# Cross-attention and experts: mask matrix with a batch per partition, kv input by DMA, odd quarters scaled on ScalarE, and a new order on every engine

**Trace summary.** How to read it: one execution, slowest core, us unless ns; L and a number is a source line. 1 busy time by engine, 2 the same in 40 slices (tenths; PEclk the granted TensorE clock), 3 DMA queues, 4 the chain that set the end, 5 groups by cost and what they waited for, 6 DMA issues and landing times.

```text
span 1906.0 us, 51539 instructions
## 1 busy us (share of the span) xinstructions
PE 1795.5 (94%) x14762; PEld 1335.8 (70%) x14762; DVE 1699.3 (89%) x7655; ACT 1476.4 (77%) x4486; POOL 1279.3 (67%) x2139
## 2 busy tenths in 40 slices
PE   5999999599999999999999999999999999999962
PEld 3777777477777777777777777777777777777731
DVE  4888888326999999999999999999999999999997
ACT  3888888477888887888888888878888888888742
POOL 3122221246788888888888888888888888888763
PEclk8999999799999999999999999999999999999975
DMA  4222222000010000111011111011111111110000
GB/s 115 55 56 57 58 58 55 20 6 20 24 26 24 24 22 21 33 27 31 24 28 29 31 26 28 25 27 28 26 27 29 29 26 27 25 30 22 22 23 18
DMA packets 121182, 61.01 MB, mean 32 GB/s; under 512 B 73201, under 2 KB 112497, under 8 KB 120901
## 3 DMA queue, kind: packets, MB, share of 16 engines
q1 hardware_dynamic: 79942, 29.93, 6.1%
q0 software_dynamic: 40960, 27.78, 6.0%
HBM read 227.03 MB, written 4.19 MB: 121 GB/s over the span
## 4 chain that ended last, share of the span: by engine, by line
PE 76%; DVE 2%; issue 1%; ACT 1%; POOL 1%; DMA 0%; SPq 0%; DVEq 0%; POOLq 0%; ACTq 0%
PE bank L848 15%; PE bank L832 13%; PE bank L884 12%; PE bank L875 12%; PE bank L866 11%; PE bank L858 6%; PE bank L843 3%; PE bank L910 1%; PE bank L893 1%; PE bank L815 1%; PE bank L901 1%; DVE bank L1392 1%; PE bank L819 0%; POOL rows L1152 0%; DVE bank L1436 0%
## 5 line engine op out<-in xcount | busy, mean ns | idle before, releaser
L1152 POOL DMA_INDIRECT rows<-in_table,index x512 | 534.6, 1044 | 146.9 <-issue 143.8
L1010 ACT ACTIVATE xprobs<-bank,ntop 128x128 f32<-128x128 f32 x1024 | 357.4, 361 | 0.6 <-DVE ntop L1193 0.6
L1139 POOL TENSOR_TENSOR xprobs<-xprobs,xinv 128x512 f32<-128x512 f32 x256 | 265.9, 1039 | 104.0 <-DVE xinv L1201 97.2
L832 PEld LDWEIGHTS bank<-kv_t,fold_a 128*128 128x128 f32 x2048 | 261.7, 194 | 81.8 <-issue 77.6
L848 PE MATMUL bank<-kv_t,xq_t 128*128 128x128 f32 x2048 | 298.2, 289 | 0.0
L884 PE MATMUL bank<-fold_g,ex_t 128*128 128x512 f32 x512 | 275.8, 621 | 17.0 <-DVE row_hit L1276 11.0
L832 PE MATMUL bank<-kv_t,fold_a 128*128 128x128 f32 x2048 | 278.6, 280 | 2.0 <-ACT xq_t L1000 1.6
L848 PEld LDWEIGHTS bank<-kv_t,xq_t 128*128 128x128 f32 x2048 | 249.3, 192 | 30.9 <-issue 0.4
L866 PE MATMUL bank<-xprobs_t,kv 128*128 128x512 f32 x512 | 263.1, 596 | 0.0
L1392 DVE SCALAR_TENSOR_TENSOR bank<-rows,lin_g,bank 128x256 f32<-128x256 f32 x512 | 245.7, 480 | 0.5
L1019 ACT ACTIVATE xprobs_t<-bank 128x512 f32<-128x512 f32 x256 | 153.2, 598 | 114.3 <-PE bank L858 114.3
(11 more groups left out here) (167 smaller groups left out, 3772.2 us busy)
## 6 DMA issues: line engine op xcount, KB each, us to landing
x_t<-in_xT SPq DMA_DIRECT2D x128, 64.0 KB, 2.1
rows<-in_table,index POOLq DMA_INDIRECT x512
xqk_t<-in_xT SPq DMA_DIRECT2D x64, 64.0 KB, 2.9
x_row<-in_x SPq DMA_DIRECT2D x64, 64.0 KB, 2.3
c_row<-in_ctx SPq DMA_DIRECT2D x128, 32.0 KB
result<-result SPq DMA_DIRECT2D x64, 64.0 KB, 1.5
factors<-in_wq_t SPq DMA_DIRECT2D x1, 512.0 KB, 4.9
factors<-in_wk_t SPq DMA_DIRECT2D x1, 512.0 KB, 6.2
```

Of the source, the lines that this page charges most:

```text
L832: last = nc.tensor.matmul(q_ps[:, h * P:(h + 1) * P], fold_a[:, 4 * c + h, :], x_tokens, start=True, stop=True)
L1010: nc.scalar.activation(probs[u % 2][:, i, :], scores_ps[u % 2][:, i * P:(i + 1) * P], ACT.Exp, bias=ntop[u % 2][:, i:i + 1], accum_out=tot ...
L1139: nc.gpsimd.tensor_tensor(probs[u % 2][:, :, :], probs[u % 2][:, :, :], inv[u % 2][:, :].rearrange("p (i k) -> p i k", k=1).broadcast_to([ ...
L1152: nc.gpsimd.indirect_dma_start(out=rows[n.slot][:, h, :], out_offset=None, in_=table, in_offset=bass.IndirectOffsetOnAxis(ap=index[n.slot] ...
```

**Old kernel.**

| | before |
|---|---|
| time, median of 3 | 1907.74 us |
| the profiled execution | 1907.7 us, span 1906.0 us |
| TensorE matmul busy | 1795.5 us (94%) |
| VectorE busy | 1699.3 us (89%) |
| ScalarE busy | 1476.4 us (77%) |
| GpSimd busy | 1279.3 us (67%) |
| granted TensorE clock, mean | 0.971 |

**Task.**

```python
x = layernorm(x + attn(x))
# cross-attention: queries from x; keys and values from [norm(ctx), norm(x)] (128 keys a batch)
kv_in = concatenate([layer_norm(ctx, g_x, b_x), layer_norm(x, g_l, b_l)], axis=1)
sim = einsum('bhid,bhjd->bhij', q * scale, k)          # 16 heads of 64
sim = where(full_mask, sim, max_neg)                   # mask on the ctx keys
out = softmax(sim) @ v @ Wout
x = layernorm(x + layer_norm(out, g_o, b_o))
# experts: 8 heads, 128 keys on each of two axes, index = ix * 128 + iy, 2048 experts
scores = top1(sx[..., :, None] + sy[..., None, :]); gate = relu(scores)
hidden = x @ W_in.T + sum_h (x . A_in[idx] * gate) * B_in[idx]
hidden = gelu(hidden)
out = hidden @ W_out.T + sum_h (hidden . A_out[idx] * gate) * B_out[idx]
x = layernorm(x + out)
```

**Change tried.**

- The mask was one partition with all batches; it becomes a matrix with one batch on each partition, repeated for four heads. The mask product picks its batch with one column of the identity, broadcast to 128 columns.
- x and ctx of a pair are brought together by DMA in one tile kv_in, so the first layer norm of the keys runs on whole tiles (2 instructions on ScalarE instead of 4).
- x is turned from X directly, and the copy x_now goes. The experts' lin moves to PSUM.
- The probabilities of quarters 1 and 3 are scaled on ScalarE by four instructions (scale on ScalarE is new); those of quarters 0 and 2 stay on GpSimd in one.
- On VectorE one maximum over four heads replaces four top-8 searches, and the gate of the last expert comes from one instruction with a sum beside it; two small products on GpSimd go as well, each for a mean.
- The stage lists of the four engines are ordered anew.

```diff
         head_of = sb("head_of", [P, 4])
-        key_mask = sb("key_mask", [1, BATCH, SEQ], BF16)
+        key_mask = sb("key_mask", [P, 4, SEQ], BF16)
         kv_gb = sb("kv_gb", [P, 2, 2, DIM])
...
             rows_i = prep_sb("rows_i", [P, KEYS], mybir.dt.int32)
-            mask_u8 = prep_sb("mask_u8", [1, BATCH, SEQ], U8)
+            mask_u8 = prep_sb("mask_u8", [P, SEQ], U8)
             u_self = prep_sb("u_self", [P, 4 * DIM])
...
                 sp.dma_start(sigmas[:, 1:2], sig_proj.rearrange("(a n) -> a n", a=1)).then_inc(self_in, 16)
-                sp.dma_start(mask_u8[:, :, :], mask.rearrange("(a b) s -> a b s", a=1)).then_inc(mask_in, 16)
+                sp.dma_start(mask_u8[:, :], mask).then_inc(mask_in, 16)
                 for n, w in enumerate((wq_t, wk_t, wv_t, wout, ffn_wq, keys_t)):
...
                 act.wait_ge(mask_in, 16)
-                nc.scalar.activation(key_mask[:, :, :], mask_u8[:, :, :], ACT.Copy, bias=NEG,
+                nc.scalar.activation(key_mask[:, :, :], mask_u8[:, :].rearrange("p (i s) -> p i s", i=1)
+                                     .broadcast_to([P, 4, SEQ]), ACT.Copy, bias=NEG,
                                      scale=-NEG).then_inc(mask_ready, 1)
...
         x_lin = bank[:, 6, 3 * P:4 * P]
+        lin = bank[:, 6, FFN + 8:FFN + 8 + EXP]
         act_turn_ps = bank[:, 7, 0:2 * P]
...
                 if n.real():
-                    wait(sp, kv_hat_done, 4 * (n.t - 1))
+                    wait(sp, kv_hat_done, 2 * (n.t - 1))
                     for b in range(2):
-                        sp.dma_start(c_row[n.slot][SEQ * (1 - b):SEQ * (2 - b), :],
-                                     ctx_in[bass.ds(n.t * P + SEQ * b, SEQ), :]).then_inc(c_loaded[n.slot], 16)
+                        own = slice(SEQ * b, SEQ * b + SEQ)
+                        sp.dma_start(kv_in[n.slot][SEQ * (1 - b):SEQ * (2 - b), b, :],
+                                     ctx_in[bass.ds(n.t * P + SEQ * b, SEQ), :]).then_inc(kv_loaded[n.slot], 16)
+                        sp.dma_start(kv_in[n.slot][own, b, :], X[own, n.t, :]).then_inc(kv_loaded[n.slot], 16)
                 n = s.at(-5)
...
                 if r.real():
-                    pe.wait_ge(x_staged, r.t + 1)
+                    pe.wait_ge(x_normed, r.t + 1)
                     wait(pe, y_read, r.t + 2 if r.at(1).real() else PAIRS)
-                    last = nc.tensor.transpose(x_turn_ps, x_now[:, :], ident[:, :])
+                    last = nc.tensor.transpose(x_turn_ps, X[:, r.t, :], ident[:, :])
                 if n.real() or r.real():
...
                 ps = scores_ps[u % 2].rearrange("p (i k) -> p i k", i=4)
-                nc.tensor.matmul(ps[:, :, SEQ * (1 - b):SEQ * (2 - b)], onesb_row[:, :],
-                                 key_mask[:, 2 * n.t + b, :].rearrange("a (i s) -> a i s", i=1)
-                                 .broadcast_to([1, 4, SEQ]), start=True, stop=False, skip_group_check=True)
+                nc.tensor.matmul(ps[:, :, SEQ * (1 - b):SEQ * (2 - b)],
+                                 identb[:, bass.ds(2 * n.t + b, 1)].broadcast_to([P, P]), key_mask[:, :, :],
+                                 start=True, stop=False, skip_group_check=True)
                 for i in range(4):
...
                     return
-                pe.wait_ge(scaled, 4 * n.t + u + 1)
+                pe.wait_ge(scaled_act if u % 2 else scaled_pool, 2 * n.t + u // 2 + 1)
                 wait(pe, turned_copied, 4 * n.t + u)
...
                 wait(act, kv_gained, n.t)
-                for half in range(2):
-                    r = slice(SEQ * half, SEQ * half + SEQ)
-                    nc.scalar.activation(kv_hat[r, half, :], X[r, n.t, :], ACT.Identity, bias=kv_shift[r, 0:1],
-                                         scale=kv_rstd[r, 0:1]).then_inc(kv_hat_done, 1)
-                    nc.scalar.activation(kv_hat[r, 1 - half, :], c_row[n.slot][r, :], ACT.Identity,
-                                         bias=kv_shift[r, 1:2], scale=kv_rstd[r, 1:2]).then_inc(kv_hat_done, 1)
+                for b in range(2):
+                    nc.scalar.activation(kv_hat[:, b, :], kv_in[n.slot][:, b, :], ACT.Identity, bias=kv_shift[:, b:b + 1],
+                                         scale=kv_rstd[:, b:b + 1]).then_inc(kv_hat_done, 1)
...
-            def stage_x(n):
-                if not n.real():
-                    return
-                wait(act, x_normed, n.t + 1)
-                wait(act, x_t_copied, n.t)
-                nc.scalar.activation(x_now[:, :], X[:, n.t, :], ACT.Copy).then_inc(x_staged, 1)
-
             def inputs_copy(s, n, r):
...
+            def scale(n, u):
+                if not n.real():
+                    return
+                act.wait_ge(inv_done, 4 * n.t + u + 1)
+                for i in range(4):
+                    last = nc.scalar.activation(probs[u % 2][:, i, :], probs[u % 2][:, i, :], ACT.Copy,
+                                                scale=inv[u % 2][:, i:i + 1])
+                last.then_inc(scaled_act, 1)
+
             def turn_copy(n, u):
...
                 if k:
-                    nc.gpsimd.tensor_tensor(o_nmean[:, :], o_mv[:, 1, 0:1], mones[:, 0:1],
-                                            ALU.mult).then_inc(o_nmean_done, 1)
-                    pool.wait_ge(o_nmean_done, n.t + 1)
-                    pool.wait_ge(o_rstd_done, 2 * n.t + 2)
-                    nc.gpsimd.tensor_tensor(o_shift[:, :], o_nmean[:, :], o_rstd[:, 1:2],
+                    wait(pool, o_rstd_done, 2 * n.t + 2)
+                    nc.gpsimd.tensor_scalar(o_shift[:, :], o_mv[:, 1, 0:1], o_rstd[:, 1:2], -1.0, ALU.mult,
                                             ALU.mult).then_inc(o_shift_done, 1)
...
                     return
-                if heads[0] == 0:
-                    wait(pool, index_done, n.t + 1)
+                wait(pool, index_done, n.t + 1)
...
                     return
-                dve.wait_ge(c_loaded[n.slot], 32 * (n.turn + 1))
+                dve.wait_ge(kv_loaded[n.slot], 64 * (n.turn + 1))
                 wait(dve, kv_mv_done, 2 * n.t)
-                nc.vector.bn_stats(kv_stats[:, 0, :], X[:, n.t, :]).then_inc(kv_stats_done, 1)
-                nc.vector.bn_stats(kv_stats[:, 1, :], c_row[n.slot][:, :]).then_inc(kv_stats_done, 1)
+                for b in range(2):
+                    nc.vector.bn_stats(kv_stats[:, b, :], kv_in[n.slot][:, b, :]).then_inc(kv_stats_done, 1)
...
                 wait(dve, gate_sum_done, n.t)
-                for h in range(4):
-                    nc.vector.max(best_y[:, 4 * (c - 2) + h, :], sims_of(c)[:, h, :]).then_inc(tops_y_done, 1)
+                nc.vector.tensor_reduce(best_y[:, 4 * (c - 2):4 * (c - 1)], sims_of(c), AX_X,
+                                        ALU.max).then_inc(tops_y_done, 1)
...
                     i = 4 * (c - 2) + h
-                    last = nc.vector.max_index(key_y[:, i, :], best_y[:, i, :], sims_of(c)[:, h, :])
+                    last = nc.vector.max_index(key_y[:, i, :], best_y[:, i:i + 1].broadcast_to([P, 8]),
+                                               sims_of(c)[:, h, :])
                 last.then_inc(sims_read, 1)
...
                                         ALU.mult, ALU.add).then_inc(row_base_done, 1)
-                dve.wait_ge(tops_y_done, 8 * (n.t + 1))
-                nc.vector.tensor_tensor(gate_sum[:, :], best_x[:, :], best_y[:, :, 0], ALU.add).then_inc(gate_sum_done, 1)
+                dve.wait_ge(tops_y_done, 2 * (n.t + 1))
+                nc.vector.tensor_tensor(gate_sum[:, :], best_x[:, :], best_y[:, :], ALU.add).then_inc(gate_sum_done, 1)
...
                     return
-                dve.wait_ge(gate_done, 3 * n.t + 1)
-                nc.vector.tensor_tensor(gate_out[:, :], gate_all[:, :], gate[n.slot][:, 0:FH],
-                                        ALU.subtract).then_inc(gate_done, 1)
-
-            def route_5(n):
-                if not n.real():
-                    return
-                dve.wait_ge(gate_done, 3 * n.t + 2)
-                nc.vector.tensor_reduce(gate[n.slot][:, FH:EXP], gate_out[:, :], AX_X, ALU.add).then_inc(gate_done, 1)
+                dve.wait_ge(index_done, n.t + 1)
+                dve.wait_ge(gate_all_done, n.t + 1)
+                wait(dve, lout_g_done, n.t - 1)
+                nc.vector.scalar_tensor_tensor(gate_out[:, :], index[n.slot][:, :], float(LAST) - 0.5, gate_all[:, :],
+                                               ALU.is_gt, ALU.mult,
+                                               accum_out=gate[n.slot][:, FH:EXP]).then_inc(gate_done, 1)
```

More of the change, by code:

```diff
@@ L287, in decoder_layer @@
         self_attention(nc, bank, x, xT, X, w_self, ident, identb, causal, head_of, eps_t, mhalf, mones)
-        cross_attention_and_experts(nc, bank, ctx_in, X, gb, kv_gb, fold_a, fold_b, ident, ones_row, onesb_row,
+        cross_attention_and_experts(nc, bank, ctx_in, X, gb, kv_gb, fold_a, fold_b, ident, identb, ones_row,
```

(130 more changed lines are left out.)

31 lines of the change are left out of this document (1 added, 30 removed).

**Predicted.** TensorE, busy for all of a 22.79 us pair, was taken to set the period for 64 pairs. From 1908 us, 10 us for the order and 2 us for the drain gave 1896 us, between 1877 and 1914.

**After the run.** Change in run time: -3.9%.

The kernel after took 1832.6 us, the median of four runs (1832.12 to 1832.93), beside 1907.4 us for the kernel before: a ratio of 0.961, with a 95% interval of 0.9593 to 0.9627.

A forecast was written before the change was run, and what follows sets the result against it.

The forecast's parts named there:

- 2 us from the drain: At the kernel's end, where VectorE's chain counts: the change should give 2 us.
- the mask product, which was held to be unchanged: On TensorE: 128 rows instead of one stream the same 256 columns, so it stays at 0.21 us.
- the two irregular stretches of 0.14 and 0.16 us: On TensorE: a similarity product of 1.00 against 0.86 us, a queries group of 1.05 against 0.89; 0.30 us a pair.
- The order's term: TensorE's two stretched groups, read as late loads or releases: new order wins half, 64 x 0.15 = 10 us.
- Off the path, but it gives slack: Work removed from VectorE, ScalarE and GpSimd is off TensorE's path; VectorE is the one engine nearly as full.
- The slack on VectorE: Eight maximum searches of 284 ns a pair go, two reductions of 683 ns come: 0.9 us less.
- their leaving GpSimd as slack only: GpSimd loses two scalings a pair; counted as off the path, with no time of its own.
- The feared way to slower: ScalarE's scalings wait for VectorE's reciprocal, delaying copies that release TensorE: 0.2 us a pair, 1921 us; slower had chance 0.22.

**Why the prediction was wrong.**

The prediction was 1896 us (1877 to 1914), a gain of 12 us, out of 10 us from a better order and 2 us from the drain. The kernel took 1832.6 us instead of 1907.4.

**The main cause is the mask product, which was held to be unchanged.** The forecast left it at 0.21 us, because it streams 256 columns either way. But on 128 rows the mask product took 0.11 us and the four scores products behind it 0.89 instead of 1.09 us, together 1.20 us a pair on the full engine. With only the mask product of the new kernel put back to one row the kernel took 1887.3 us, 54.7 us more than 1832.6; with only the new mask product in the old kernel it took 1876.3 us, 30 us less than before. The traces show the mechanism: the 128-row weight load started 0.43 us ahead of its product, during the product before; the one-row load started only together with its own product, and the load of the next product was not hidden behind the mask product either. A version on 64 rows took 1887.7 us with the same late load, so what counts here is whether the product uses all 128 rows as its neighbours do. That it was the change of the number of rows between neighbours, and not a small number as such, was not tried apart: all the neighbours have 128.

The Trainium skill, page "TensorE: Matmul & The Clock Gate", section "Step-by-step: what each phase is for", says that weight loads are pulled ahead of products in flight when the row groups don't conflict or the load goes to the background buffer, and that the row count does not matter for the length of a load. This case's trace agrees on the length (0.09 us for one and 64 rows, 0.10 us for 128) and shows loads that were pulled ahead only when all 128 rows were used. The same page, "Why this matters for your kernels", says that a single product on 32 rows takes as long as one on 128; between 128-row products, one on 1 or 64 rows here took 0.21 instead of 0.11 us and cost 0.30 us with the products behind it, and the measurement decides.

**The sign was there in the trace before.** The four scores products took 1.09 us and the four products of the queries, of the same shape, 0.89 us in the same chain. A group that is slower than its twin, always behind the same odd instruction and with no wait, was the larger loss, 4 x 0.20 us and 4 x 0.10 us a pair. The prediction priced only the two irregular stretches of 0.14 and 0.16 us.

**The order's term was right in kind and too small.** The forecast saw two stretched groups on TensorE in a pair, 0.14 and 0.16 us too long, read them as late loads or releases, and counted on half of their 19 us. With everything but the mask product new, the kernel took 1887.3 us, 19 us less than the 1906.4 us of before beside it, and a pair 22.47 instead of 22.80 us. In the pair read, both stretches are gone, and 0.10 us at the inputs' transposes besides, while 0.07 us came on at another group. The stretched queries did have a late load in the trace before: 0.03 us ahead of the first product, against 0.42 us ahead at the group that took 0.89 us. The scaling on ScalarE and the small edits are in the 19 us too; order alone was not run.

**The 2 us from the drain were wrong.** From the last layer norm of the cross-attention's output to the end the kernel after took 1.5 us longer, not less. The first such layer norm came 2.5 us earlier, and the other 73.8 of the 74.8 us lie between.

**"Off the path, but it gives slack" was right for the old TensorE time and too weak for the new one.** Once TensorE's work was about 21.5 us a pair, VectorE, busy for 99% of the steady stretch in the kernel after, set part of the time. With the new mask product alone in the old kernel a pair stayed at 22.37 us, as TensorE waited 0.74 us a pair for VectorE, which itself waited 0.6 us for ScalarE's hidden values. One maximum in place of four searches took off another 17 us (1859.4 us), and the rest of the change 27 us; with it VectorE's wait for ScalarE, still 0.5 us a pair, was gone. Put back singly in the new kernel, the four searches cost 12 us (1844.9 us).

**The slack on VectorE was mis-sized.** The forecast priced the exchange of searches at 0.9 us a pair, a sum of durations. Exchanged alone, it changed VectorE's busy time by 0.20 us (in the old kernel) and 0.24 us (in the new one), since searches in a row overlap. In the whole change VectorE went from 22.04 to 21.42 us in the pairs read.

**The place of the two moved scalings was not priced.** The forecast took their leaving GpSimd as slack only. With the two scalings back on GpSimd, at one untuned place, the kernel took 1884.6 us, 52 us more. GpSimd was not full (81% busy). In every pair looked at, a product of VectorE with both operands in SBUF ran beside a scaling and took 1.37 to 1.73 us instead of 0.42 us, which is 0.98 us a pair by the means of all such products, and a pair became 0.89 us longer. VectorE was the full engine (busy 99% of the time). That the scaling beside it makes the product longer is read from this coincidence; it was not tried with the scaling at a place without one.

**The feared way to slower did not come.** It was that the scalings in ScalarE's list hold up the copies that release TensorE. ScalarE took eight scalings more and had 19.96 us of work a pair, as the forecast said (near 20), in 21.50 us. TensorE had no wait over 0.4 us between 600 and 1600 us, and the 8 listed there were for VectorE.

**What to carry to other kernels.**

In a full TensorE stretch compare groups of equal shape: if one is slower with no wait, look at the instruction ahead of it, and in the timeline at whether the weight loads start before their product is due. A mask or bias product on few rows between 128-row products can be made a 128-row product, with a column of the identity that picks the row. When the full engine gets 5% faster, reckon the next ones at once, by their waits and by the distances between the starts of their instructions and not by sums of durations: part of the gain stays with them until they are relieved too. When work moves to another engine and the time grows, compare the mean durations of the instructions that were not moved: here one VectorE product a pair had become three times as long.

**What the runs showed of the hardware that was not expected.**

- Between f32 products on 128 rows, a bf16 product on 1 or 64 rows cost 0.10 us more itself and 0.20 us more at the products behind it than one on 128 rows (0.21 and 1.09 us against 0.11 and 0.89 us), with weight loads of equal length.
- A VectorE product of two operands in SBUF (128x256, f32) took 1.37 to 1.73 us instead of 0.42 us when a GpSimd scaling of 1.05 us ran beside it, once in each of 30 pairs; in the kernel after none met one in that stretch, and none took over 0.5 us.
- Back-to-back gathers of GpSimd start 1.3 us apart, of which 0.30 us show as idle, so beside its busy share of 81% at least another 9% went by between gathers.
- Moving the sums of the experts' products (lin) from SBUF to PSUM made the accumulator read on VectorE longer, from 79 to 137 ns, eight times a pair, or 0.46 us by these durations. The same read of sums that stayed in SBUF took 83 ns before and 81 ns after. The line of the groups after:

```profile
L1362 DVE DVE_READ_ACCUMULATOR2_ANT bank<- 128x1 f32 x112 | 15.3, 137 | 0.0
```
